# Reordering the work beside the second half of the down product in a fused Macaron block (float32, Strassen-like gate/up product)

### What is the reference?

```python
x = x + 0.5 * ffn(layernorm(x), w_gate, w_up, w_down)
x = x + scan_layer(layernorm(x), W, lam_logit, eta, gamma, beta)
x = x + 0.5 * ffn(layernorm(x), w_gate, w_up, w_down)

def ffn(x, w_gate, w_up, w_down):          # 512 -> 2048 -> 512
    return (silu(x @ w_gate.T) * (x @ w_up.T)) @ w_down.T

def scan_layer(x, W, lam_logit, eta, gamma, beta):
    z = x @ W.T
    m[t, :, k] = sigmoid(lam_logit)[k] * m[t-1, :, k] + z[t]     # 4 decays k
    h = z + sum_k m[:, :, k] * eta[k]
    return gamma * layernorm(h) + beta
```

### What does the change do?

In the window, ScalarE's copy of the high part `d1_hi(p, m + 3)` goes from the start of step m to its end, behind the placing of the next input. On VectorE the window becomes one loop over m: `norm_x` and `blocks_x` of rows 4 to 7 all come ahead of `d1_lo(p, 4)` (before, `d1_lo(p, 4)` came ahead of row 4 and `d1_lo(p, 5)` between rows 6 and 7), `add_y0` comes between `d1_lo(p, 5)` and `d1_lo(p, 6)`, `lo_x` of T4 and B22 come ahead of `add_y1`, and in phase 0 so do both calls of `gu_lo`. In the first four products of phases 1 and 2, `stats_z(p, 2)` goes behind the two `c22` and `stats_z(p, 3)` behind `gated21`. GpSimd no longer waits for the scans ahead of `add_beta`, and does all eight in one row.

```diff
--- before.py
+++ after.py
@@ -868,8 +868,6 @@
                 d1_hi(p, 1)
                 d1_hi(p, 2)
                 for m in range(16):
-                    if m + 3 < 16:
-                        d1_hi(p, m + 3)
                     if p < PH - 1:
                         k = p + 1
                         if 1 <= m < 5:
@@ -891,6 +889,8 @@
                         if p == 0 and m == 12:
                             gu_hi_a(17)
                             gu_hi_b(17)
+                    if m + 3 < 16:
+                        d1_hi(p, m + 3)
 
         @block.gpsimd
         def _(pool):
@@ -980,15 +980,10 @@
                     rstd_z(p, c)
                     if c == 1:
                         place_z_first(p)
-
-                pool.wait_ge(total_done, 8 * (p - 1) + 4)
-                for v in range(4):
+                for v in range(8):
                     add_beta(p, v)
                 for s in range(4):
                     rstd_post(p, s)
-                pool.wait_ge(total_done, 8 * p)
-                for v in range(4, 8):
-                    add_beta(p, v)
                 rstd_x(p + 1, 0)
                 rstd_post(p, 4)
                 rstd_x(p + 1, 1)
@@ -1365,14 +1360,15 @@
                         norm_z(p, v)
                         blocks_z(p, v)
                 gated11(u)
+                c22(g)
+                c22(u)
                 if beside:
                     stats_z(p, 2)
-                    stats_z(p, 3)
-                c22(g)
-                c22(u)
                 lo0(u, 0)
                 gated22(u)
                 gated21(u)
+                if beside:
+                    stats_z(p, 3)
                 c12(g)
                 lo0(u, 1)
                 c12(u)
@@ -1419,49 +1415,44 @@
                             d1_lo(p, 3)
                     stats_x(k, 2)
                     stats_x(k, 3)
-                    d1_lo(p, 4)
-                    for r in range(4, 8):
-                        norm_x(k, r)
-                        blocks_x(k, r)
-                        if r == 6:
-                            d1_lo(p, 5)
-                    d1_lo(p, 6)
                 else:
-                    for m in (3, 4, 5, 6):
-                        d1_lo(p, m)
-                for q in range(ST):
-                    add_y0(p, q)
-                for m in range(7, HT):
-                    d1_lo(p, m)
-                    if m < 9 and p < 2:
-
-                        stats_z(k, m - 7)
+                    d1_lo(p, 3)
+                for m in range(16):
+                    if m == 3:
+                        for q in range(ST):
+                            add_y0(p, q)
                     if p < PH - 1:
-                        if m == 10:
+                        if m in (0, 1):
+                            for r in (2 * m + 4, 2 * m + 5):
+                                norm_x(k, r)
+                                blocks_x(k, r)
+                        if p < 2 and m in (5, 6):
+
+                            stats_z(k, m - 5)
+                        if m == 8:
                             t_of(k, T1)
                             t_of(k, T2)
-                        if m == 11:
+                        if m == 9:
                             t_of(k, T3)
                             t_of(k, T4)
-                        if m == 12:
+                        if m == 10:
                             lo_x(k, B11)
                             lo_x(k, B21)
-                        if m == 13:
+                        if m == 11:
                             lo_x(k, T2)
                             lo_x(k, T3)
-                        if m == 14:
+                        if m == 12:
                             lo_x(k, T1)
-                add_y1(p, 0)
-                add_y1(p, 1)
-                if p == 0:
-                    gu_lo_a(17)
-                add_y1(p, 2)
-                add_y1(p, 3)
-                if p < PH - 1:
-                    lo_x(k, T4)
-                    lo_x(k, B22)
-                if p == 0:
-                    gu_lo_b(17)
+                            lo_x(k, T4)
+                        if m == 13:
+                            lo_x(k, B22)
+                        if p == 0 and m == 14:
+                            gu_lo_a(17)
+                            gu_lo_b(17)
+                    if 0 < m < 13:
+                        d1_lo(p, m + 3)
+                for q in range(ST):
+                    add_y1(p, q)
 
             stats_x(0, 0)
             stats_x(0, 1)
```

### What did one profiled run look like?

The page is one execution under the profiler, slowest core; times in us unless marked ns, Lnnn a source line. Parts: engine busy times, 40 slices in busy tenths (PEclk is TensorE's granted clock), DMA queues, the critical chain, the costliest instruction groups (busy, mean ns, idle before and its releaser), DMA issues.

```text
span 1028.4 us, 12538 instructions
## 1 busy us (share of the span) xinstructions
PE 1018.6 (99%) x4512; PEld 841.1 (82%) x4512; DVE 672.8 (65%) x1013; ACT 398.4 (39%) x655; POOL 168.6 (16%) x199
## 2 busy tenths in 40 slices
PE   9999999999999999999999999999999999999998
PEld 8888888887888888788788888887878888888887
DVE  7755666597988687857888877785676333333342
ACT  6644545464433622224632363231263322222311
POOL 3123332135300200210530020021050000000000
PEclk9999999999999999999999999999999999999999
DMA  6688876577667565548646764453775655565256
GB/s 205 232 325 317 306 263 246 214 248 252 237 225 234 176 194 167 182 144 275 226 164 228 234 215 153 143 184 134 234 255 191 229 184 189 194 205 190 85 192 204
DMA packets 61517, 217.88 MB, mean 212 GB/s; under 512 B 6160, under 2 KB 15376, under 8 KB 53776
## 3 DMA queue, kind: packets, MB, share of 16 engines
q1 hardware_dynamic: 60880, 216.03, 62.1%
q10 hardware_dynamic: 576, 1.05, 0.3%
HBM read 170.92 MB, written 46.14 MB: 211 GB/s over the span
## 4 chain that ended last, share of the span: by engine, by line
PE 90%; DVE 5%; issue 1%; DMA 1%; POOL 1%; DVEq 0%; ACT 0%; POOLq 0%; ACTq 0%
PE ps_a L1513 8%; PE ps_a L1514 7%; PE ps_a L1515 7%; PE ps_b L1513 7%; PE ps_b L1514 7%; PE ps_b L1515 7%; PE ps_d L1513 6%; PE ps_d L1514 6%; PE ps_d L1515 6%; PE ps_c L1514 6%; PE ps_c L1513 6%; PE ps_c L1515 6%; PE aux L1513 2%; PE aux L1514 2%; PE aux L1515 2%
## 5 line engine op out<-in xcount | busy, mean ns | idle before, releaser
L1015 DVE TENSOR_TENSOR tmp<-tmp,ps_c 128x512 f32<-128x512 f32 x59 | 40.4, 685 | 136.6 <-PE ps_c L1515 134.1
L1513 PE MATMUL ps_a<-xt,gu 128*128 128x512 f32 x304 | 118.3, 389 | 0.0
L1515 PE MATMUL ps_a<-xt,gu 128*128 128x512 f32 x304 | 118.3, 389 | 0.0
L1514 PE MATMUL ps_a<-xt,gu 128*128 128x512 f32 x304 | 118.3, 389 | 0.0
L1513 PE MATMUL ps_b<-xt,gu 128*128 128x512 f32 x286 | 111.7, 391 | 1.7 <-ACT tmp L591 1.6
L1515 PE MATMUL ps_b<-xt,gu 128*128 128x512 f32 x286 | 111.3, 389 | 0.0
L1514 PE MATMUL ps_b<-xt,gu 128*128 128x512 f32 x286 | 111.3, 389 | 0.0
L1515 PE MATMUL ps_d<-dn,hid 128*128 128x512 f32 x256 | 99.6, 389 | 0.0
L1513 PE MATMUL ps_d<-dn,hid 128*128 128x512 f32 x256 | 99.6, 389 | 0.0
L1514 PE MATMUL ps_d<-dn,hid 128*128 128x512 f32 x256 | 99.6, 389 | 0.0
L1515 PE MATMUL ps_c<-xt,gu 128*128 128x512 f32 x236 | 91.8, 389 | 0.0
(11 more groups left out here) (204 smaller groups left out, 2128.9 us busy)
## 6 DMA issues: line engine op xcount, KB each, us to landing
dn<-dn_kept SPq DMA_DIRECT2D x112, 512.0 KB, 3.4
gu<-gu_kept SPq DMA_DIRECT2D x46, 1024.0 KB, 5.1
gu<-gu_kept SPq DMA_DIRECT2D x46, 768.0 KB, 5.4
gu_kept<-gu SPq DMA_DIRECT2D x14, 1024.0 KB, 4.4
gu_kept<-gu SPq DMA_DIRECT2D x14, 768.0 KB, 4.2
dn_kept<-dn SPq DMA_DIRECT2D x16, 512.0 KB, 5.1
h_t<-w_ffn_in SPq DMA_DIRECT2D x18, 256.0 KB, 4.7
x_tok<-w_ffn_in SPq DMA_DIRECT2D x18, 256.0 KB, 5.1
```

The costliest lines, as they stand in the source:

```text
L1015: dve.tensor_tensor(dst, u3s(si), p5_bank(si)[:, :], ALU.add).then_inc(c22_done, 1)
L1513: pe.matmul(dst, a_hi, b_hi, start=start, stop=False, skip_group_check=chained)
L1514: pe.matmul(dst, a_hi, b_lo, start=False, stop=False, skip_group_check=chained)
L1515: return pe.matmul(dst, a_lo, b_hi, start=False, stop=stop, skip_group_check=chained)
```

### How long did it take before?

| | |
|---|---|
| time, median of 3 runs | 1028.52 us (1027.63 to 1030.2) |
| profiled execution, its own time | 1030.2 us |
| its span in the profile | 1028.4 us |
| TensorE (PE) busy | 1018.6 us, 99% of the span |
| VectorE (DVE) busy | 672.8 us, 65% |
| ScalarE (ACT) busy | 398.4 us, 39% |
| GpSimd (POOL) busy | 168.6 us, 16% |
| granted TensorE clock | 1.00 of full speed |
| HBM read and written | 170.92 MB and 46.14 MB |

### Faster or slower?

New time over old: 1.0057, so slower.

| | before | after |
|---|---|---|
| time, median of 6 runs | 1029.39 us (1027.63 to 1031.7) | 1035.03 us (1034.21 to 1037.3) |
| ratio to before | | 1.0057 (95% interval 1.004 to 1.0074) |
| profiled execution, its own time | 1030.2 us | 1034.2 us |
| its span | 1028.4 us | 1032.4 us |
| TensorE busy | 1018.6 us | 1019.4 us |

The change made the kernel 0.57% slower, 5.6 us by the medians; the two profiled executions are 4.0 us apart. TensorE is busy for as long as before and stands still for longer: 13.0 us in place of 9.8. The view of its waits names them (waited for, us in total, times, longest). The diff has shifted the lines: L1504 is the matmul that was L1513, and L1263 is the `d1_lo` that was L1268.

A forecast was written before the change was run, and what follows sets the result against it. The prediction took TensorE to bound the kernel, busy for 1018.6 of 1028.4 us. Its terms, 4.8 - 1.1 - 1.9 - 0.4 - 0.6, summed to +0.8 us, giving 1029.3 us, range 1026.8 to 1032.2.

The forecast's parts named there:

- within 0.3%: Whole kernel: the predicted outcome class, time within 0.3% of before, chance 0.76; slower by over 0.3% had 0.16.
- the sets: Phases' sets: add_beta leaves the busy end of the scans, VectorE runs freer, perhaps 0.6 of 1.6 us behind silu saved.
- the windows: The three windows: new waits less what is given back there, forecast at +1.4 us.
- New waits for step 4: Each of three windows: step 4's low part ends near 489.1, wanted at 487.57; about 1.6 us each, 4.8 in all.
- The waits for down weights: Second and third window: with TensorE later, the fetch meets less of the x reload; 1.9 of 2.2 us goes.
- the later low-part waits of the first window: First window: GpSimd starts placing about 1.3 us earlier, so later waits for low parts go, 1.1 us.
- smaller gaps: First window: other small gaps, with prod1 waiting a little for the later add_y1, come out perhaps 0.4 us better.
- The slower case that was named: First window's end waits for both gu_lo, fetches stay slow, VectorE never catches up: 3 us more lost, near 1033 us.

### Why the prediction missed

**The cause of the loss.** The low part of step 4 comes behind four normalised and turned rows, and TensorE waits for it in each of the three windows: 1.9, 1.7 and 2.2 us. With only this order changed in the kernel before (the low parts of steps 4 and 5 behind the rows), the kernel took 1033.51 us, 0.35% (0.21 to 0.49%) more; with all the window edits but an early low part of step 4 it took 1030.45 us, 0.09% more (0.0 to 0.18%). Making step 4's low part early again in the whole change brought its loss from 0.57 to 0.27%.

**The direction and the bound.** The forecast was 1029.3 us and "within 0.3%", with the new waits as its largest term. TensorE does bound the kernel (busy 1018.6 us before, 1019.4 after), and most of the loss does lie in its waits. The sum was wrong: +0.8 us forecast, +5.6 measured, outside the range. Of the 4.8 us between them, 2.5 lie in the sets (-0.6 forecast, +1.9 in the two profiled executions) and 0.6 in the windows (+1.4 and +2.0). The other 1.7 us is nearly all what the medians hold beyond the profiled pair (5.6 and 4.0): the changed kernel's profiled execution lay 0.8 us below its median and that of the kernel before 0.8 us above its own. For the first half the clock, below, is the likely reason; the second wasn't looked into.

**New waits for step 4, forecast 1.6 us a window and 4.8 in all.** The mechanism held and the size was low: 5.8 us. The figure was read in the second window, where 1.7 came, and copied to the other two; the third had 2.2. In the changed kernel step 4's low part began 12.1, 12.1 and 12.4 us after the window's first down product. The third wait is longer than the first by the same 0.3 us, so each window had to be read by itself.

**The granted clock, not in the sum at all.** Behind the wait of 2.1 to 2.2 us in the third window two traces (all the window edits alone, and only the order of the low parts) show the clock at 0.50, which is the 1.2 GHz level, for 3.4 us: matmuls took 0.43 us and not 0.23, and the third window lasted 44.9 us where the changed kernel's profiled execution, with the clock at 1.00, had 43.2. That is 1.7 us lost in one fall. Of the changed kernel's seven executions, three had a mean clock of 0.996 or 0.998, at 1035.6 to 1037.3 us; the other four lay at 1034.2 to 1034.5. The falls go with the late low part of step 4: in the three kernels that have it, 11 of 18 executions had a mean clock of 0.998 or less; in the two that have the window edits with this low part early, none of 22, and in the kernel before, 3 of 43. One fall of 3.4 us to half makes a mean of 0.998. The Trainium skill, page "TensorE: Matmul & The Clock Gate", section "What's actually happening", states that the array's clock is gated between these two levels by how busy the engine has been; the trace agrees that the fall followed a standstill. What decides whether it falls in a given execution wasn't tested, and where it fell in the executions without a trace isn't known.

**What comes back.** The waits for down weights (2.2 us) and the later low-part waits of the first window (1.1 us) did go, as forecast. The forecast's reason for the weights, a fetch that meets less of the reload of x, is borne out: with step 4 late the fetch was issued 4.37 us behind the reload in the second window, in place of 2.35. Moving the low part early again brought the down-weight waits back (1.9 us) in the kernel with the sets as before. In the trace that kept the new sets they stayed away from the second and third window, with the fetch 2.38 us behind the reload. So TensorE's lateness takes them away, but they can be missing without it. GpSimd began placing 1.1 us earlier in the first window, near the forecast's 1.3; with the window edits and step 4 early it was 0.5 us earlier, and 0.7 us of the later low-part waits stayed. The 0.4 us that the forecast gave to smaller gaps wasn't measured by itself. How long the fetch takes in other executions isn't known.

**The sets, forecast -0.6 us, measured +1.9.** This is the step that failed in sign. The 1.6 us of waits that the forecast put behind ScalarE's silu are waits for a copy of a sum of products (`copy_u3`, line 591). They went altogether, not by 0.6 us, and moving `add_beta` alone brought that about, at 0.9991 (0.9981 to 1.0) of the time before: the VectorE multiplication whose result ScalarE takes just ahead of that copy began beside `add_beta` and took 1.15 us, and 0.69 without it. What was left out is the other end of the two moves. The first four `add_beta` now run beside the first scans, where two scans take 3.88 us and not 2.33, and these scans begin 2.0 us later (281.85 us against 279.82), 0.6 of which is the later end of the first window; `c22` of set 2 comes late behind them, and TensorE waits 0.6 us for it in each of the two phases. Ahead of the scans, the second pair of moved statistics holds `c12` of set 0 and with it ScalarE's copy of the first product of set 2, and TensorE waits 0.5 us for that, again in both phases. The forecast has no term for the statistics.

By the starts of the matmuls these stops are longer than the waits that are listed. Matmuls that nothing holds start 0.23 us apart; in phase 1 of the changed kernel three starts lie 0.88, 0.97 and 0.54 us behind the one before, the last of them in set 3, whose first product ScalarE copies only behind the high part of the scan's result. The next start is late as well, by 0.1 us each time. That is 2.0 us a phase, where the stop for `copy_u3` in the kernel before (1.19 us between starts) had cost 1.1: nearly all of the +1.0 and +0.9 us.

The statistics alone cost 0.08% (-0.03 to 0.18%), `add_beta` alone nothing; by the profiles the sets took 0.8 us more with the first alone and 0.7 less with the second alone, and 1.9 more in the whole change. So the two moves cost more together than apart. By the times they cost about 0.18% together, the difference between the kernels with and without them when both make step 4's low part early; that is 1.9 us, with room for 0.5 to 3. How much of it needs the window edits too wasn't tested.

**The slower case that was named** had the end of the first window wait for both calls of `gu_lo`, about 3 us. It was small: `add_y1` behind them held TensorE for 0.8 and 0.7 us in the two kernels with the window edits and step 4 early, and there is no such wait in the changed kernel, where TensorE is late already.

### What carries over to other kernels?

When an engine that must not stop is fed through a few buffers, read each hand-over against its own deadline in every stage: one instruction a window, placed behind 4.7 us of uncritical work, made 0.30 of the change's 0.57%, and no two windows had the same wait. Count a standstill of TensorE of 2 us as the wait and, in some executions, 1.7 us more of lower clock. Work that is moved away from a busy stretch arrives in another one; look at what runs beside it there, and at two moves that end in the same place together.

### What did the runs show of the hardware?

- A standstill of TensorE of 2.1 to 2.2 us was followed within a microsecond or two by 3.4 us at a granted clock of 0.50, in two of three profiled executions that had it in the third window; waits of 1.5 to 1.9 us in the other windows of the three left the clock at 1.00. In the changed kernel's profiled execution 2.2 us left it at 1.00 too.
- After a stop TensorE lost more than the wait that is listed for it: with 0.81 us listed, two matmuls started 1.19 us apart and the next 0.34 us later, where 0.23 us is usual, 1.1 us in all.
- Four `add_beta` additions on GpSimd in a row took 7.34 to 7.65 us beside the first scans and 5.88 to 6.19 us where they ran in the kernel before, and the VectorE instructions with them were slower: 1.78 us for a scan in place of 1.17, 1.72 us for a scaled addition in place of 0.73. The Trainium skill, page "SBUF — State Buffer", section "Who interferes with whom", states that a VectorE instruction with two inputs in SBUF contends with a GpSimd instruction that reads SBUF; the trace agrees for both forms, which here read two or three operands from SBUF.
